# Expert tiles taken two at a time, with joint copies and row buffers given back early, in a decoder block's mixture of experts

### What does this kernel compute?

```python
x = x + attn(layernorm(x)); x = x + cross_attn(layernorm(x), ctx)
xf = layernorm(x).reshape(-1, 256)
probs = softmax(xf @ Wg.T); topw, topi = top_k(probs, 2)
gates = (one_hot(topi, 16) * (topw / topw.sum(-1, keepdims=True))[..., None]).sum(1)
for e in range(16):
    out = out + gates[:, e:e+1] * ((silu(xf @ W1[e]) * (xf @ W3[e])) @ W2[e])
x = x + out
```

### What was edited?

The step now handles two tiles (in_pairs). TensorE does turn_rows(s+4, s+5), turn_hidden(s, s+1), up(s+2, s+3) and down(s, s+1); up and down wait for both parts of their input at their start. The copies out of PSUM and the lower parts are made for both tiles in one instruction, 512 elements wide (rows_hi, hidden_hi, rows_in, hidden_in). The gates and ids of a tile are copied aside when its rows have been turned (row_ends), so the row buffer is free from then on, and the load into it waits for that alone. ScalarE weights the even results, VectorE the odd ones. On ScalarE both tile-number loads and both load issues stand between the joint copies and the two gate halves. At the start, two ups and the edge matmuls come ahead of the loop, and VectorE does the whole edge chain ahead of rows_in(2, 3). The diff, cut to its core:

```diff
--- before.py
+++ after.py
...
-        sidx = sb("sidx", [P, GB], I32)
+        sidx, gate = sb("sidx", [P, 2 * GB], I32), sb("gate", [P, 2 * GB])
...
-        xgT = tuple(sb(f"xgT_{part}", [P, 2, DC, P], F32R)[:, :, :, :] for part in ("hi", "lo"))
+        xgT = tuple(sb(f"xgT_{part}", [P, 4, DC, P], F32R)[:, :, :, :] for part in ("hi", "lo"))
...
+        def wait_result(eng, s, u):
+            if u % 2:
+                eng.wait_ge(odd_ready, s + 1)
+            else:
+                eng.wait_ge(even_ready, s + 2)
...
+        def in_pairs(step, eng, begin=None):
+
+            for u in range(0, GB, 2):
+                step(u, u, 2, False)
+            with eng.Fori(0, (SLOT_TILES // GB - 2) // 2) as g:
+                if begin is not None:
+                    begin()
+                for u in range(0, 2 * GB, 2):
+                    step(g * 2 * GB + (GB + u), (GB + u) % (2 * GB), 2, False)
+            if begin is not None:
+                begin()
+            for u in range(0, LEFT, 2):
+                step(SURE + u, GB + u, min(2, LEFT - u), True)
+
+        def those_from(s, u, ahead, last):
+
+            return [(s + n, (u + n) % (2 * GB)) for n in range(ahead, ahead + 2)
+                    if not (last and u + n >= GB + LEFT)]
...
-            def scatter(s, u):
+            def scatter(s, u, w):
                 hold(pool, sidx_ready, s + 1)
-                hold(pool, yg_ready, s + 1)
+                pool.sem_inc(held)
+                wait_result(pool, s, u)
                 hold(pool, may_add, s + 1)
...
             def turn_rows(s, u):
-                pe.wait_ge(rows_loaded[u], (s - u) * PER + 16)
+                if not (isinstance(s, int) and s < 2):
+                    pe.wait_ge(xgT_ready, s - 1)
+                pe.wait_ge(rows_loaded[u % GB], (s - u % GB) * PER + 16)
...
-                pe.wait_ge(xgT_hi, s + 1)
+                pe.wait_ge(xgT_ready, s + 1)
                 for c in range(DC):
                     part(0, e13_hi[:, c], c, c == 0, False)
                     part(0, e13_lo[c], c, False, False)
-                pe.wait_ge(xgT_ready, s + 1)
...
                 if not (isinstance(s, int) and s < 2):
-                    pe.wait_ge(yg_ready, s - 1)
-                pe.wait_ge(hidT_hi, s + 1)
+                    wait_result(pe, s - 2, u)
+                pe.wait_ge(hidT_ready, s + 1)
...
-                pe.wait_ge(hidT_ready, s + 1)
                 part(1, 0, e2a[0], P, False, False)
...
             turn_rows(0, 0)
             turn_rows(1, 1)
             up(0, 0)
...
+            up(1, 1)
+            pe.wait_ge(edges_loaded, 16 * 2)
+            for o in range(2):
+                last_mm = mm(ps[0:1, 7, o * P:(1 + o) * P], edge[:, o, D:D + 1], ident[:, :])
+            last_mm.then_inc(edge_ps, 1)
+            turn_rows(2, 2)
+            turn_rows(3, 3)
+
+            def two_tiles(s, u, n, last):
+                for v in those_from(s, u, 4, last):
+                    turn_rows(*v)
+                for k in range(n):
+                    turn_hidden(s + k, u + k)
+                for v in those_from(s, u, 2, last):
+                    up(*v)
+                if first(s):
                     pe.wait_ge(e2_loaded, 16 * 3)
...
+                    pe.wait_ge(ranges_ready, 1)
+                for k in range(n):
+                    down(s + k, u + k)
+
+            in_pairs(two_tiles, pe, expert_at.clear)
...
+            def rows_hi(*tiles):
+                s, u = tiles[0]
+                n = len(tiles)
+                act.wait_ge(xgT_ps, s + n)
+                copy(xgT[0][:, u % 4:u % 4 + n], ps[:, 0:n, 0:D].rearrange("p n (c s) -> p n c s", c=DC)).then_inc(xgT_hi, n)
...
-                hold(act, sidx_ready, s - (GB - 1))
-                hold(act, yg_ready, s - (GB - 1))
...
-            rows_hi(0, 0)
-            rows_hi(1, 1)
+            rows_hi((0, 0), (1, 1))
             gate_half(0, 0)
...
+            gate_half(1, 1)
+            rows_hi((2, 2), (3, 3))
+
+            def two_tiles(s, u, n, last):
+                hidden_hi(s, u, n)
+                ahead = those_from(s, u, 4, last)
+                if ahead:
+                    rows_hi(*ahead)
+                if not last:
+                    tiles = [tile_of(s + GB + k) for k in range(2)]
+                    hold(act, sidx_ready, s + 2)
+                    for k in range(2):
+                        load_rows(s + GB + k, u + k, tiles[k])
+                for v in those_from(s, u, 2, last):
+                    gate_half(*v)
+                rows_out(s, u)
...
+            def rows_out(s, u):
                 if not (isinstance(s, int) and s < GB):
-                    hold(dve, scattered[u], (s - u) * PER + 16)
...
+                    hold(dve, scattered[u % GB], (s - u % GB) * PER + 16)
+                dve.wait_ge(e2_ps, s + 1)
+                dve.tensor_scalar(yg[:, u % GB, :], ps[:, 6 + u % 2, 0:D], gate[:, u:u + 1], None, ALU.mult)\
+                    .then_inc(odd_ready, 2)
+
+            def row_ends(*tiles):
+                for s, u in tiles:
+                    if not (isinstance(s, int) and s < 2 * GB):
+                        hold(dve, scattered[u % GB], (s - u % GB) * PER)
+                    dve.tensor_copy(gate[:, u:u + 1], xg[:, u % GB, D + 1:D + 2])
+                    dve.tensor_scalar(sidx[:, u:u + 1], xg[:, u % GB, D:D + 1], float(NT * P), None, ALU.add)\
+                        .then_inc(sidx_ready, 1)
...
+            rows_in((0, 0), (1, 1))
+            row_ends((0, 0), (1, 1))
             product(0, 0)
...
+            product(1, 1)
+            edge_rows()
+            meeting_tiles()
+            numbers_of_tiles()
+            rows_in((2, 2), (3, 3))
+            row_ends((2, 2), (3, 3))
+
+            def two_tiles(s, u, n, last):
+                hidden_in(s, u, n)
+                ahead = those_from(s, u, 4, last)
+                if ahead:
+                    rows_in(*ahead)
+                    row_ends(*ahead)
+                for v in those_from(s, u, 2, last):
+                    product(*v)
+                if n == 2:
+                    rows_out(s + 1, u + 1)
...
```

More of the change, by code:

```diff
@@ L793, in _ @@
                     .then_inc(edges_loaded, 16)
-            def scatter(s, u):
+            def scatter(s, u, w):
                 hold(pool, sidx_ready, s + 1)
-                hold(pool, yg_ready, s + 1)
+                pool.sem_inc(held)
+                wait_result(pool, s, u)
                 hold(pool, may_add, s + 1)
-                pool.indirect_dma_start(out_rows, bass.IndirectOffsetOnAxis(sidx[:, u:u + 1], 0), yg[:, u, :], None,
+                pool.indirect_dma_start(out_rows, bass.IndirectOffsetOnAxis(sidx[:, w:w + 1], 0), yg[:, u, :], None,
                                         bounds_check=NT * P - 1, oob_is_err=False, compute_op=ALU.add).then_inc(scattered[u], 16)
-            in_groups(lambda s, u, last: scatter(s, u), pool)
+            for u in range(GB):
+                scatter(u, u, u)
+            with pool.Fori(0, (SLOT_TILES // GB - 2) // 2) as g:
+                for u in range(2 * GB):
+                    scatter(g * 2 * GB + (GB + u), u % GB, (GB + u) % (2 * GB))
+            for u in range(LEFT):
+                scatter(SURE + u, u, GB + u)
         @block.tensor
@@ L1559, in _ @@
-            rows_hi(1, 1)
+                act.activation(yg[:, u % GB, :], ps[:, 6 + u % 2, 0:D], ACT.Copy, scale=gate[:, u:u + 1])\
+                    .then_inc(even_ready, 2)
+            rows_hi((0, 0), (1, 1))
             gate_half(0, 0)
[L1562 to L1573, removed]
@@ L2031, in numbers_of_tiles, with rows_in @@
                 last.then_inc(ranges_ready, 1)
[L2033 to L2036, removed]
+            def rows_in(*tiles):
+                s, u = tiles[0]
+                n = len(tiles)
+                dve.wait_ge(xgT_hi, s + n)
+                dve.tensor_tensor(xgT[1][:, u % 4:u % 4 + n], ps[:, 0:n, 0:D].rearrange("p n (c s) -> p n c s", c=DC),
+                                  xgT[0][:, u % 4:u % 4 + n].bitcast(F32), ALU.subtract).then_inc(xgT_ready, n)
             def product(s, u):
@@ L2056, in _ @@
             dve.wait_ge(hid_zero, 1)
-            rows_in(0, 0)
-            rows_in(1, 1)
+            rows_in((0, 0), (1, 1))
+            row_ends((0, 0), (1, 1))
             product(0, 0)
-            def slot_tiles(s, u, last):
-                if not (last and u + 2 >= LEFT):
-                    rows_in(s + 2, (u + 2) % GB)
-                if not (last and u + 1 >= LEFT):
-                    product(s + 1, (u + 1) % GB)
-                hidden_in(s, u)
-                scatter_index(s, u)
-                if isinstance(s, int) and s in (1, 2, 3):
-                    (edge_rows, meeting_tiles, numbers_of_tiles)[s - 1]()
```

73 lines of the change are left out of this document (23 added, 50 removed).

### What does the profiler show before the change?

The page is one execution under the profiler, slowest core; times in us unless marked ns, Lnnn a source line. Parts: engine busy times, 40 slices in busy tenths (PEclk is TensorE's granted clock), DMA queues, the critical chain, the costliest instruction groups (busy, mean ns, idle before and its releaser), DMA issues. The chain is left out here.

```text
span 805.7 us, 20983 instructions
## 1 busy us (share of the span) xinstructions
PE 787.9 (98%) x5911; PEld 752.7 (93%) x5912; DVE 590.7 (73%) x1720; ACT 435.4 (54%) x1193; POOL 393.1 (49%) x560
## 2 busy tenths in 40 slices
PE   9999999999999999999999999999999999999995
PEld 8899999999999999999999999999897899999994
DVE  4757778878787878878887878778767566666663
ACT  4473554637273554547373654547255376767773
POOL 2432134543545354544545344544436368687886
PEclk9999999999999999999999999999999999999998
DMA  9786673755647392846657392849779458677780
GB/s 271 253 282 225 224 267 93 278 173 197 242 167 273 109 315 83 285 157 211 228 174 267 122 309 85 289 151 331 271 284 363 134 104 135 120 126 129 132 140 2
DMA packets 105961, 161.19 MB, mean 200 GB/s; under 512 B 10704, under 2 KB 69648, under 8 KB 105040
## 3 DMA queue, kind: packets, MB, share of 16 engines
q1 hardware_dynamic: 80544, 132.89, 48.0%
q0 software_dynamic: 14800, 17.61, 12.1%
q10 hardware_dynamic: 10576, 10.19, 4.7%
HBM read 50.14 MB, written 112.47 MB: 202 GB/s over the span
## 5 line engine op out<-in xcount | busy, mean ns | idle before, releaser
L799 POOL DMA_INDIRECT out<-narrow,sidx x79 | 122.9, 1555 | 46.0 <-DVE sidx L2053 18.7
L1284 ACT ACTIVATE xn3T<-ps 128x512 f32<-128x512 f32 (+1 forms) x18 | 10.3, 574 | 138.9 <-PE ps L819 134.5
L808 PE MATMUL ps<-w_hi,fT_hi 128*128 128x256 f32 x256 | 78.5, 307 | 0.0
L1349 ACT ACTIVATE phi<-ps,nmax 128x128 f32<-128x128 f32 x256 | 73.7, 381 | 8.6 <-DVE nmax L1755 8.6
L1611 DVE TENSOR_TENSOR fT_lo<-relu_v,fT_hi 128x512 fp32r<-128x512 f32 x64 | 54.0, 844 | 32.1 <-ACT relu_v L1363 32.0
L808 PE MATMUL ps<-w_hi,fT_lo 128*128 128x256 f32 x256 | 72.3, 282 | 0.0
L808 PE MATMUL ps<-w_lo,fT_hi 128*128 128x256 f32 x256 | 72.2, 282 | 0.0
L1363 ACT ACTIVATE relu_v<-ps,b_sb 128x256 f32<-128x256 f32 x128 | 69.1, 540 | 0.0
L1362 ACT ACTIVATE fT_hi<-ps,b_sb 128x256 fp32r<-128x256 f32 x128 | 68.1, 532 | 1.0 <-PE ps L808 1.0
L808 PE MATMUL ps<-hT_hi,w_hi 128*128 128x256 f32 x256 | 67.1, 284 | 0.0
L808 PE MATMUL ps<-hT_hi,w_lo 128*128 128x256 f32 x256 | 66.9, 283 | 0.0
(11 more groups left out here) (330 smaller groups left out, 2702.5 us busy)
## 6 DMA issues: line engine op xcount, KB each, us to landing
expert_rows<-zero_rows SPq DMA_DIRECT2D x16, 4352.0 KB, 16.0
narrow<-expert_rows ACTq DMA_DIRECT2D x71, 136.0 KB, 2.5
expert_up_hi<-X SPq DMA_DIRECT2D x16, 352.0 KB, 2.8
e_hi<-expert_up_hi SPq DMA_DIRECT2D x2, 2816.0 KB, 9.9
part_raw<-in_E SPq DMA_DIRECT2D x30, 176.0 KB
expert_up_lo<-part_raw SPq DMA_DIRECT2D x15, 352.0 KB, 3.1
e_lo<-expert_up_lo SPq DMA_DIRECT2D x2, 2464.0 KB, 13.0
X<-in_x SPq DMA_DIRECT2D x16, 256.0 KB, 3.2
```

The costliest lines, as they stand in the source:

```text
L799: pool.indirect_dma_start(out_rows, bass.IndirectOffsetOnAxis(sidx[:, u:u + 1], 0), yg[:, u, :], None, bounds_check=NT * P - 1, oob_is_err ...
L808: return pe.matmul(out_, lhsT, rhs, start=start, stop=stop)
L1284: return act.activation(out_, in_, ACT.Copy)
L1349: last = act.activation(phi[:, g, h, :], ps[:, g, h * M:(h + 1) * M], ACT.Exp, bias=nmax[:, g, h:h + 1])
```

### How long did it take before?

| | |
|---|---|
| runs | median 809.23 us of 3 (807.84 to 809.84) |
| profiled execution | 807.51 us |
| its span (first to last instruction) | 805.7 us |
| mean granted TensorE clock | 0.995 |
| busy share of the span: PE, DVE, ACT, POOL | 98%, 73%, 54%, 49% |

### What was expected?

TensorE was taken as busy throughout, with at most 3.7 us to win, and GpSimd as behind almost to the end. Steady +6.7, start +4.0, end +0.5 gave +11.2 on 807.5, 818.7; forecast 820 us, range 810.5 to 827.5.

### Did it help?

Change in run time: +1.5%.

The changed kernel takes 820.64 us (median of 4, 819.01 to 821.45) against 808.85 us for the kernel before, a ratio of 1.0146 (95% interval 1.0130 to 1.0161). Its profiled execution took 819.01 us with a span of 817.2, 11.5 above the 805.7 of before.

What follows compares the result with a forecast made beforehand.

Steps and rivals of the forecast that it cites:

- Start and end: Before tile 2's up, +4.0 us; from tile 76's up to the last scatter, +0.5 us.
- the steady term: From tile 2's up to tile 76's: 37 pairs at 4.21 us plus 2.6 of reloads, +6.7 us (bounds -3.7 and +18).
- ScalarE's order and the register load behind the late hidden rows: Each pair: ScalarE loads delay gates, hidden rows ready at 4.33, next up's weights 0.74 us later; period 4.21 us.
- Joint copies at nothing: Hidden copies ahead of the first down: covered, so no cost; without cover 0.05 to 0.1 us a pair.
- The cover of 0.3 us: Joint lower half ends at 2.46, first down due at 2.82; the start behind a wait uses it almost wholly.
- The start: Edge chain on VectorE delays rows 2 and 3, so tile 2's up starts at 640.5 instead of 636.46: +4.0 us.
- The sign of being wrong that I named: On TensorE: the prediction is wrong if the clock falls after the start's gap; no size given.
- Rival A: TensorE's register load does not wait, only joint copies hold down: P 4.07 at most, +6.0, 815.2 us; chance 0.18.
- Rival B: Not slower: ScalarE's loads cost 0.62 us a tile and hide behind joint copies; P 4.00, 810.0 us; chance 0.18.
- Its account of the limit: GpSimd's scatter pitch bars a gain of more than 2.4 us, allowing a last scatter at 799.6; gain chance 0.06.
- Its base: GpSimd before the change: 1.86 us pitch plus 6.9 us of landing waits gives 798.5, against a last scatter at 799.43.

Runs made afterwards that it cites:

- e2_numbers_ahead: Changed kernel with TensorE loading all experts' numbers of a step ahead of the row transposes, not just ahead of up and down: 841.20 us, ratio 1.0398 to before.
- e6_gates_and_split: Changed kernel with one row load and issue ahead of each gate half, and hidden copies and lower parts made tile by tile: 815.89 us, ratio 1.0078 to before.
- e1_gates_between: Changed kernel with one row load and its issue ahead of each gate half on ScalarE, instead of both ahead of both: 817.24 us, ratio 1.0094 to before.
- e11_before_out: Kernel before the change with the expert stage's hardware loop written out, nothing else changed: 806.97 us, ratio 0.9981 to before.
- e10_all_moves_out: Changed kernel with gates between loads, hidden copies split, next number between up and down, rows 2 and 3 turned earlier, loop written out: 810.25 us, ratio 1.0015.
- e5_numbers_between: Changed kernel with the number load for the next step's first up moved between the second up and the downs: 820.79 us, ratio 1.0137 to before.
- e9_loop_written_out: Changed kernel with the expert stage's hardware loop written out on every engine: 819.11 us, ratio 1.0125 to before.

### Why was the prediction right, and where its parts were off?

- **Total, 820 against 820.64.** Start and end were right to 0.3 us each, the steady term 1.3 too high. That the total came so near is in part luck: inside the steady term errors of +1.2, -3.8, +1.7 and -0.4 us offset one another, and what was left of them met 1.33 us of scatter ahead of the changed code.
- **ScalarE's order and the register load behind the late hidden rows.** Shown by the pair's rows, to 0.04 us in place, by the gates' move, which took over half of the lost time at the first up (its interval 0.224 to 0.155 us, 0.11 undisturbed), and by e2_numbers_ahead, which took all of it there. The size was off both ways: 4.2 us at the first up (forecast 3.0), for a reason that stays open; 1.0 at the second (4.8), whose load was priced at 0.13 a pair and cost 0.03.
- **Joint copies at nothing.** This is the step that failed. The cover of 0.3 us was counted from the end of the lower half to the due time of down's matmul; the start behind a wait was named there, but put into the sum at nothing. It is 0.24 us from that end to down's first weights, and the lost time at the first down is 1.7 us here. Splitting the copies gave 1.1 us of the steady part alone and 3.4 once the gates were moved. The Trainium skill's sentence (Perfetto Trace Analysis, section Optimizing Scalar/DVE Operations) on breaking up instructions of engines that are not saturated but hold up others fits that: the steady part from tile 4 on falls from 151.2 to 147.8 us where e6_gates_and_split splits the copies on top of e1_gates_between.
- **The start.** Right in place (edge chain ahead of the lower half) and size (+4.25 against +4.0); moving it gave 1.7 us in the rows and 2.5 in the median. The sign of being wrong that I named, a fall of the clock after the start's gap, is not there in the changed kernel's profiled execution (1.00 throughout), but it is in four others with the same start (last section).
- **Rival A** (the register load passes the wait) is refuted: the load began 0.15 us after the wait's end in 24 of 37 pairs, and ahead of it in none. Its other half, that the joint copies alone can hold down back, was true. The Trainium skill's account (Perfetto Trace Analysis, section Per-engine timelines, Tensor Engine Instruction), by which a waiting instruction goes to a wait queue and leaves the sequencer free for the next, does not agree with these rows where a register load stands behind the waiting instruction.
- **Rival B** did not come about: ScalarE's loads took 1.83 us (723.50 to 725.33) for two tiles, above its 0.80 a tile, and did not hide. Its account of the limit held once the moves had made P = 4.00: at 148.1 us steady GpSimd's pitch ends the run, and the pairs come out level with before. Its base, that GpSimd was behind by itself before, was too strong: the 6.9 us of waits were added to a pitch that already has 0.30 us of each of the six, and e11_before_out gained 2.2 us.
- **Open.** Whether the scatters' landings or their issue set the end in e10_all_moves_out was not separated by an experiment. In its trace GpSimd waits for the landing order four times, 8.4 us in all (3.5 of it ahead of the third scatter), the last time until 766.88, and the last nine scatters follow at its pitch. Taking the order of landings away would leave two scatters free to add to one row, and was not tried. The joint copies of the rows, unlike those of the hidden rows, were not split by themselves.

### What carries over to other kernels?

A tuned pipeline at 98% of one engine can lose more from longer instructions than it gains from fewer: ask of each joined copy when its first consumer is due, and add the time from a wait to the first instruction behind it. Two loops of equal length hide each other, so an edit that gives nothing alone should be tried with its rival's cure before it is dropped. In these rows a register load was free only behind long work that had been issued already, one at a time, and cost time behind a late wait.

### What did the hardware show beyond what was expected?

TensorE's queue had only about three weight loads of lead when it came to the number loads of e2_numbers_ahead, so that two loads of 0.3 us with their register instructions left the array idle for 0.48 us in each pair. On ScalarE two row-load issues joined took 0.84 us, and the gates behind them started 0.10 us after their end.

At the new start TensorE is idle for stretches, and in four of the seven profiled experiments that keep this start (e1_gates_between, e5_numbers_between, e6_gates_and_split, e9_loop_written_out) its granted clock then fell to 0.50, the 1.2 GHz level, for some 3 us. In e6_gates_and_split it was busy for 1.12 of the 3.00 us before:

```profile
634.00:637.00 3.00, 1.12 (x7) 0.76 (x6) 0.93 (x5) 0.60 (x1) 0.56 (x1) 1.00 0.70 210
637.50:640.00 2.50, 2.50 (x10) 2.03 (x10) 0.46 (x2) 0.49 (x2) 0.00 (x0) 0.50 0.51 146
```

In the profiled executions of the changed kernel, of both kernels with the order of before and of the three with the start moved, it stood at 1.00 there. So a gap at the start can cost more than its own length, here 1.35 us; in how many executions it does is not shown, as only one of each kernel has a trace.
